# Two moves in the FFN tile: the divide ahead of the norm's product on VectorE, and the last token's copy from VectorE to ScalarE

### Which function is being tuned?

```python
def _layer(x, wqkv, qs, ksc, wo, lg, lb, w1, b1, w2, b2):
    h = shift_token(x)
    q, k, v = jnp.split(h @ wqkv, 3, axis=-1)
    ...
    q, k = rotary_xpos(l2norm(q) * qs, l2norm(k) * ksc)
    o = local_attention(q, k, v)          # windows of 64, softmax
    x = x + o @ wo
    h = shift_token(x)
    mu, var = h.mean(-1, keepdims=True), h.var(-1, keepdims=True)
    h = (h - mu) / jnp.sqrt(var + 1e-05) * lg + lb
    a, g = jnp.split(h @ w1 + b1, 2, axis=-1)
    return x + (a * jax.nn.gelu(g, approximate=False)) @ w2 + b2

x = x + 0.5 * _L0_ffn_ref(_layernorm(x, axis=-1), ...)
x = x + _L0_attn_ref(_layernorm(x, axis=-1), ...)
x = x + 0.5 * _L0_ffn_ref(_layernorm(x, axis=-1), ...)
```

### Which lines change?

The copy of the last token leaves `add_attention` on VectorE and becomes the third ScalarE activation of `shift_tokens`, behind a wait for the two shift copies. It now runs right after the tile's `x1` was read, not at the head of the next tile. VectorE waits for it by the new semaphore `carried`; `before_layer` clears column 0 in place of column P. On VectorE `divide(n, 1)` moves ahead of `scale_centred(f)`.

```diff
@@ act
-            for s in (csq_ready, lv_ready, rstd_ready, h2_staged):
+            for s in (csq_ready, lv_ready, rstd_ready, h2_staged, carried):
                 act.sem_inc(s, 1)
@@ act, shift_tokens
                 nc.scalar.activation(h2[0:64, :, :], x1[0:64, :, 1:P + 1], ACT.Copy)
                 nc.scalar.activation(h2[64:128, :, :], x1[64:128, :, 0:P], ACT.Copy).then_inc(h2_staged, 1)
+                act.wait_ge(h2_staged, f.now())
+                nc.scalar.activation(x1[:, :, 0:1], x1[:, :, P:P + 1], ACT.Copy).then_inc(carried, 1)
@@ dve, before_layer
-                nc.vector.memset(x1[:, :, P:P + 1], 0.0).then_inc(x1_zero, 1)
+                dve.wait_ge(carried, l * NT + 1)
+                nc.vector.memset(x1[:, :, 0:1], 0.0).then_inc(x1_zero, 1)
@@ dve, add_attention
-                dve.wait_ge(h2_staged, f.before())
-                nc.vector.tensor_copy(x1[:, :, 0:1], x1[:, :, P:P + 1]).then_inc(x1_before, 1)
-                dve.wait_ge(x1_before, f.it + 1)
+                dve.wait_ge(carried, f.before())
                 dve.wait_ge(wo_ready, f.now())
@@ dve, turn
+                if n:
+                    divide(n, 1)
                 if f:
                     scale_centred(f)
                 if n:
-                    divide(n, 1)
                     maximum(n, 2)
```

More of the change, by code:

```diff
@@ L437, in ffn_phase @@
         u = sb("u", [HC, CH, B * P])
-        zeroed, x1_zero, x1_before, sums_seen = (sem(s) for s in ("zeroed", "x1_zero", "x1_before", "sums_seen"))
+        zeroed, x1_zero, carried, sums_seen = (sem(s) for s in ("zeroed", "x1_zero", "carried", "sums_seen"))
         ht_staged = [sem(f"ht_staged{i}") for i in range(2)]
```

### Where does the old version spend its time?

How to read it: one execution, slowest core, us unless ns; L and a number is a source line. 1 busy time by engine, 2 the same in 40 slices (tenths; PEclk the granted TensorE clock), 3 DMA queues, 4 the chain that set the end, 5 groups by cost and what they waited for, 6 DMA issues and landing times. The chain is left out here.

```text
span 2422.3 us, 49222 instructions
## 1 busy us (share of the span) xinstructions
PE 2272.3 (94%) x17324; PEld 1076.9 (44%) x17324; DVE 1804.6 (75%) x2550; ACT 1503.2 (62%) x1989; POOL 768.7 (32%) x692
## 2 busy tenths in 40 slices
PE   5999999999998879999999999997999999999997
PEld 2555555555555312222222222223555555555554
DVE  4767767777775489989989899934777777777774
ACT  3566666666665416767767677775656656656654
POOL 3433334434432351112112212003444344344340
PEclk8999999999999859999989999998999999999999
DMA  5121121121120160211211211001112112112111
GB/s 142 43 49 35 39 48 35 40 49 35 39 48 14 57 138 8 52 30 38 50 31 35 46 38 36 23 1 40 43 42 47 33 42 48 34 42 47 34 40 37
DMA packets 156712, 104.53 MB, mean 43 GB/s; under 512 B 105286, under 2 KB 132208, under 8 KB 154288
## 3 DMA queue, kind: packets, MB, share of 16 engines
q1 hardware_dynamic: 122032, 72.32, 13.0%
q0 software_dynamic: 32656, 29.30, 5.6%
q10 hardware_dynamic: 1904, 1.31, 0.2%
HBM read 34.68 MB, written 8.65 MB: 18 GB/s over the span
## 5 line engine op out<-in xcount | busy, mean ns | idle before, releaser
L1589 DVE TENSOR_REDUCE att_neg_half<-psum 128x1 f32<-128x512 f32 x1024 | 655.1, 684 | 41.8 <-PE psum L1491 39.8
L1564 ACT ACTIVATE xs<-psum 128x1024 f32<-128x1024 f32 x512 | 496.2, 1022 | 247.7 <-PE psum L1513 245.9
L1061 POOL TENSOR_TENSOR f_rot<-f_rot 128x1024 f32<-128x1024 f32 x128 | 302.2, 2361 | 559.0 <-DVE f_rot L915 559.0
L910 DVE TENSOR_TENSOR f_rot<-psum,tab 128x1024 f32<-128x1024 f32 x128 | 156.8, 1225 | 271.0 <-ACT f_sq L757 201.2
L1073 POOL TENSOR_TENSOR f_rot<-f_rot,f_rnorm 128x1024 f32<-128x1024 f32 x128 | 243.4, 1901 | 283.9 <-ACT f_rnorm L774 283.9
L541 PE MATMUL psum<-wqkv,f_hT 128*128 128x512 f32 (+1 forms) x512 | 254.8, 622 | 32.1 <-DMA f_hT<-xs 16.7
L1513 PE MATMUL psum<-Q,K 96*128 96x512 bf16 x1024 | 273.9, 390 | 11.6 <-issue 10.9
L1524 PE MATMUL psum<-xs 128*9 128x512 f32 x2048 | 274.1, 608 | 0.6 <-ACT xs L1564 0.6
L1491 PE MATMUL psum<-Km,Qm 32*128 32x512 bf16 x704 | 167.8, 411 | 12.3 <-PEq L118 10.2
L787 ACT ACTIVATE f_rot<-f_rot 128x1024 f32<-128x1024 f32 x128 | 135.3, 1057 | 70.5 <-DVE f_rot L930 69.9
L915 DVE TENSOR_TENSOR f_rot<-psum,tab 128x512 f32<-128x512 f32 x256 | 163.7, 681 | 0.0
(11 more groups left out here) (149 smaller groups left out, 3725.4 us busy)
## 6 DMA issues: line engine op xcount, KB each, us to landing
f_v_mix<-f_v_cur SPq DMA_DIRECT2D x256, 130.0 KB, 2.3
f_qkT<-f_qkT SPq DMA_DIRECT2D x128, 128.0 KB, 2.2
Q<-qk_parts POOLq DMA_DIRECT2D x16, 576.0 KB, 2.3
K<-qk_parts POOLq DMA_DIRECT2D x48, 192.0 KB, 9.2
f_hT<-xs SPq DMA_DIRECT2D x128, 64.0 KB, 2.1
qk_parts<-parts SPq DMA_DIRECT2D x16, 256.0 KB, 4.7
Qm<-qk_parts POOLq DMA_DIRECT2D x40, 64.0 KB, 2.3
Km<-qk_parts POOLq DMA_DIRECT2D x80, 32.0 KB, 2.4
```

The costliest lines, as they stand in the source:

```text
L910: nc.vector.tensor_tensor(rot[b][:, :].rearrange("p (q h d) -> p q h d", q=2, h=FH), qk, one, ALU.mult)
L1061: nc.gpsimd.tensor_tensor(rot[b][:, :], rot[b][:, :], rot2[b % 2][:, :], ALU.add).then_inc(add_done, 1)
L1564: nc.scalar.activation(probs_of(u % 2, 2 * e, 2).rearrange("p (a n) -> p a n", a=2), e_slot(e), ACT.Exp, scale=float(DH) ** -0.5).then_inc ...
L1589: last = nc.vector.tensor_reduce(neg_half[:, q.slot(ahead), row, kc:kc + 1], bank[:, :], AX.X, ALU.max, negate=True)
```

### What were the times without the change?

| what | value |
|---|---|
| time, median of 3 runs | 2416.65 us (2415.31 to 2418.84) |
| time of the profiled execution | 2424.09 us |
| its span | 2422.3 us |
| TensorE (PE) busy | 2272.3 us, 94% |
| VectorE (DVE) busy | 1804.6 us, 75% |
| ScalarE (ACT) busy | 1503.2 us, 62% |
| GpSimd (POOL) busy | 768.7 us, 32% |
| the copy of the last token (L950) | 32 times, median 1418 ns |
| gated matmul (L629) idle for VectorE's gate (L963) | 36.4 us in 60 times |
| exponential (L787) idle for VectorE's shifted scores (L930) | 69.9 us in 80 times |
| divide (L938) idle for the output matmuls (L592) | 23.3 us in 44 times |

### What was predicted before the run?

The prediction took a chain through VectorE, from the second step's maximum to the second gated matmul, to bound each FFN tile. Nothing for the copy and 5.8 us lost by the swap gave 2422 us, likely within 2414 to 2428.

### Faster or slower?

Change in run time: +0.26%.

| kernel | median us | ratio to the kernel before, 95% interval |
|---|---|---|
| before | 2417.46 (20 runs) | 1 |
| changed | 2424.27 (20 runs) | 1.0026 (1.0017 to 1.0035) |

What follows compares the result with a forecast made beforehand.

Steps and rivals of the forecast that it cites:

- What bounds the turn: FFN tile, some 45 us: the start of the second step's maximum on VectorE sets it, through to the second gated matmul.
- The copy counts nothing: Moving the last token's copy takes 1.42 us off VectorE, off the chain, and fits ScalarE's idle time: no gain counted.
- The price of the swap: Second step on VectorE: waiting for output matmuls delays the maximum about 0.35 us in 12 looped tiles, 0.1 us in 16.
- The sum: Loss over the 28 looped FFN tiles: 12 x 0.35 + 16 x 0.1 = 5.8 us.
- The way to the other side: Earlier divide closes TensorE's pre-transpose wait, or first divide starts earlier: 0.3 us in 28 tiles, 2408 us; over 0.2% faster: 0.14.

### Why was the prediction right?

The swap is the cause of the loss. With the order of the divide and the norm's product changed alone, the kernel took 2426.56 us against 2417.85 us for the kernel before (ratio 1.0042, 1.0026 to 1.0059). With the copy moved alone it took 2417.12 us (ratio 0.9995, 0.9984 to 1.0005). Both together, the change, took 2424.27 us against 2417.46 us (1.0026, 1.0017 to 1.0035). In the new order VectorE waits for output matmuls where it used to do the product, and the maximum that bounds the turn comes 0.37 us later in the turns of layer 1 and 0.11 us later in those of layer 0.

*What bounds the turn.* The prediction said: not TensorE's 94%, but a chain from the second step's maximum on VectorE over the exponential, the table load, the GELU and the gate to the second gated matmul. This held. When the divide went ahead of the sums of squares as well, VectorE's wait there rose from 0.28 to 1.40 us in layer 1 and from 0.01 to 1.14 us in layer 0, and every looped turn rose by some 1.12 us, from 45.41 to 46.53 us in layer 0 and from 45.81 to 46.93 us in layer 1; the kernel took 2460.0 us. From the start of the maximum to the second gated matmul it was 6.47 to 6.49 us in every looped turn of the kernel before, of the changed one and of this one.

*The copy counts nothing.* It took 1.42 us of VectorE in each looped turn, and the prediction gave it no gain, since the divide behind it waits for TensorE's outputs anyway. This held on that path: with the copy gone, VectorE stood idle 1.75 us ahead of that divide in place of 0.21 us, and the divide started 0.05 us behind the last of its matmuls in either case. On ScalarE the same copy takes 210 ns, and no loss came of it. A small gain on another path was not foreseen. With the copy moved alone, the turns of layer 1 in the last FFN took 45.43 us against 45.55 us in the kernel before, and the period ahead of them 45.02 us against 45.40 us, together 1.0 us. The times of the launches can't tell 1 us from nothing (ratio 0.9984 to 1.0005), and each kernel has one trace.

*The price of the swap.* VectorE was free at the end of the sums, slightly before the output matmuls of batch 1 ended. In the old order it used that time for the product. In the new order it waits, and then does the divide, the product and the maximum. The prediction took 0.35 us for 12 turns, from a turn of the first FFN, and 0.1 us for 16, from a turn of the last. What tells them apart is the layer: from the first rotation of the second step to the maximum it was 4.90 us in all 28 looped turns before, and in the changed kernel 5.27 us in the 12 turns of layer 1 and 5.01 us in the 16 of layer 0. With the swap alone against the copy alone, the turns were longer by 45.81 - 45.43 = 0.38 us in layer 1 and by 45.41 - 45.30 = 0.11 us in layer 0. In the kernel before, the turns of layer 1 in the last FFN were already 0.12 us longer than in the first (45.55 against 45.43 us), so the change added 0.26 us there and 0.37 us in the first FFN. In the first turn of layer 1 it added 0.37 us in the first FFN and nothing in the last (45.40 against 45.39 us).

*The sum.* 12 x 0.35 + 16 x 0.1 = 5.8 us was forecast, and 6.3 us (4.1 to 8.5) measured. By the periods of the two traces the looped turns cost less than that: 6 x 0.37 + 5 x 0.26 us in layer 1 and 16 x 0.11 us in layer 0, 5.3 us together. But the forecast left out the turn that empties the pipeline, behind the loops. There the period was 41.37 us with the copy alone and 41.97 us with the swap alone and in the changed kernel, 0.6 us for each of the two FFN phases. (The kernel before has 43.05 and 42.90 us there, but TensorE's granted clock in its profiled execution was 0.96 in both stretches, where it was 1.00 in the other kernels; so this term is read between those.) That makes 5.3 + 1.2 = 6.5 us. The mechanism and the sign were right; that the sum came within 0.5 us is in part luck, since the missing 1.2 us and the cheaper turns of layer 1 in the last FFN offset each other in part.

*The way to the other side* was that the earlier divide would close TensorE's wait ahead of the output transposes and TensorE would keep the gain. The wait closed in part (from 129.3 to 106.6 us over the launch, weight loads included), but it opened again one piece later. Ahead of the gated matmuls the waits for the gate rose from 36.4 to 47.0 us and those for ScalarE's eviction of the values from 2.1 to 21.3 us. Nor did the freed 1.4 us let the first divide start earlier, as said of the copy.

### What carries over to other kernels?

An instruction placed behind another on the same engine is free as long as the other's input is not there yet. Before two pieces are swapped, compare when each one's input arrives with when the engine comes free. Here the product was ready and the divide was 0.3 us short of its input, and the swap turned a full slot into a wait on the path to the maximum. Busy time taken off an engine is worth nothing on its path if the next instruction there waits for another engine: follow it to the next wait first. And where the launches of one kernel spread over 0.5%, as here, the period of one turn in the trace, steady within 0.07 us in one phase and layer, settles an effect of 0.1 us in each turn.

### What did the runs show of the hardware?

The copy of four columns in 128 partitions took 1.42 us on VectorE in 30 of its 32 turns, but 0.16 us in the last turn of each FFN. What differs is GpSimd. Two timelines of the kernel before show the copy begin while a GpSimd addition runs, and end just behind it:

```profile
477.51 2.35 POOL L1061 TENSOR_TENSOR f_rot<-f_rot 128x1024 f32<-128x1024 f32 x1 [5.45 <-DVE f_rot L915]
478.47 1.42 DVE L950 COPY f_x<-f_x 128x4 f32<-128x4 f32 x1
```

The addition ended at 479.86 and the copy at 479.89, and all 30 slow copies ended 0.02 to 0.03 us behind such an addition; in the last turn, at 787.13, no GpSimd instruction ran, and the copy took 0.16 us. The reading is that the copy waited some 1.26 us for the addition, and this is argued from the two kinds of turn; it was not tried apart. The Trainium skill, page "SBUF — State Buffer", section "SBUF: two separate sides", says that VectorE and GpSimd share a pair of SBUF ports as an exclusive lock: a GpSimd operation takes it, and so does a VectorE operation in a two-port mode or with two SBUF inputs, and whichever starts first holds it for its whole instruction. The trace agrees, if the copy ran in such a mode, which no run shows. The page says that ScalarE never waits for another engine's port; this case does not test that, since the copy on ScalarE took 209 to 212 ns in all 32 turns of the changed kernel, but no GpSimd instruction ran beside any of them.

VectorE did not start equally soon everywhere. In the changed kernel its first rotation of the second step started 0.24 us after ScalarE's squares ended in layer 1 and 0.50 us after in layer 0 (488.84 to 489.08 and 2001.02 to 2001.52). This is why the swap cost less in layer 0: VectorE came to the divide 0.26 us later there, when the matmuls had nearly ended, and stood idle ahead of it for 0.01 us in place of 0.28 us. What causes the later start was not examined.

The same start accounts for the 0.12 us by which the kernel before was slower in layer 1 of the last FFN. These are its rotations in a turn of layer 1 of the first FFN and of the last:

```profile
486.73 1.23 DVE L910 TENSOR_TENSOR f_rot<-psum,tab 128x1024 f32<-128x1024 f32 x1 [2.28 <-ACT f_sq L757]
2185.92 1.23 DVE L910 TENSOR_TENSOR f_rot<-psum,tab 128x1024 f32<-128x1024 f32 x1 [2.40 <-ACT f_sq L757]
```

There the rotation started 0.35 to 0.36 us after the squares in five turns and 0.61 us after in the first, against 0.24 us in the first FFN. The swap alone, which also has the copy on VectorE, shows the same late starts in the same six turns, but it hides them in its wait ahead of the divide, and its turns are no longer for it. The three kernels with the copy on ScalarE have 0.24 us in all twelve turns of layer 1. So the late start goes with the copy on VectorE in the five traces; how the one would cause the other is open.
